# Attention on one Trainium2 core: the second pair of query and key products is moved ahead of the weighted sum, whose two halves become one block

## The chip, the cores and the metric

The program runs on one core of one Trainium2 chip. The metric is the device time in microseconds (us) of one execution; of several executions the median is told. One more execution was taken by the hardware profiler, and all rows below are from it.

## What is computed

A decoder layer on `x` (8 sequences x 256 positions x 128 features, so 2048 tokens): attention with a layer norm ahead, a cross attention of slots with three rounds of a GRU cell, a mixture of 8 experts, each with a residual and a layer norm. The change lies in the first part:

```python
ln_out = (inputs_q - mu) * rsqrt(var + 1e-6) * ln_scale + ln_bias     # 2048 tokens x 128
qkv = einsum('sbh,htk->stbk', ln_out, qkv_kernel)                     # 128 -> 3 x 16 heads x 64
logits = einsum('qbhd,kbhd->bhqk', q, k) / 8                          # causal over the 8 sequences' axis
attn = softmax(where(causal, logits, -1e10))
ctx = einsum('bhqk,kbhd->qbhd', attn, v)
out = einsum('sbk,kh->sbh', ctx, out_kernel)                          # 1024 -> 128
```

## The kernel before

Everything is written by hand for each engine: five blocks (`sync`, `gpsimd`, `tensor`, `vector`, `scalar`), each a straight program, joined by semaphores. Nothing is scheduled by a tool, so the order on PE is the order of the lines from L635 on.

The 2048 tokens are 16 chunks of 128 (`T` = 16), in four groups of `GL` = 4. A loop of 16 steps, `for n in range(T)` (L648 for PE, L1040 for DVE, L1453 for ACT), holds the attention as a software pipeline. In step n, PE does in this order:

- `scores(n + 1)` (L545): 32 products of 32x64, from head pairs' queries `qT` and zero-padded keys `kz`, into PSUM bank 2 or 4 (L560);
- in steps 2 and 6 `turn_tokens`, four transposes (L511);
- `output(n - 1)` (L582): 8 products of 128x128 from `ctxT` and `wo` into bank 7 (L589);
- `project(n + 5, ...[:1])` (L524): query and key of the first head pair of the step, each three products of 128x512 (L517 to L519, high and low parts of the operands), while n + 5 < 16, so in steps 0 to 10;
- `weigh(n, 0)` (L564): 32 small products, the weighted sum of half the heads (L576), which wait for `probs`, `s_free` and `ring_free`;
- `project(n + 5, ...[1:])`: query and key of the second head pair;
- `weigh(n, 1)`: the other 32 small products; the last one raises `pv_full`;
- `values(n + 4)` (L536): two groups of three 128x512 products, in steps 0 to 11.

Steps 11 to 15 project nothing. In 11 to 14 small products for the next part (L597 to L621) stand at that place, and in 12 to 15 both halves of the weighted sum already stand behind each other.

The queries, keys and values go through a ring of three PSUM banks (0, 1, 6). `order` (L272) numbers the users of the ring; `claim` (L501) lets PE write user i only when ACT has freed user i - 3 (`ring_free`), and ACT frees them in the same sequence. In a step the users are q of pair a, k of pair a, q of pair b, k of pair b, and two values. So k of pair b may start once ACT has copied away q of pair a (L1389), and the first value once ACT has copied k of pair a (L1391, L1392).

ACT does in step n: `exponent(n + 1)` (L1401), which waits for DVE's `shifted`, then `keep_heads(n + 5)` (L1386: for each pair one 128x512 copy of q and two 64x512 copies of k), then `context_low(n)` (L1407), which waits for `pv_full`, then `keep_values`.

DVE does in step n: `mask_scores` (L941), `shift` (L949: a maximum, a subtraction), `residual(n - 1)`, `divide` and `turn_blocks` (L955 to L967), `context_high(n)` (L969), which waits for `pv_full`, and then what the step adds: statistics of the context (L1056) in steps 0 to 7, `context_scale` in steps 8 and 9 (L1060, L1063), `first_scale` and `first_norm` in steps 10, 11 and 13.

Of the kernel before, what the change touches and what calls it, by code (L numbers as in the profile page):

```python
# [38 lines left out]
def build(nc, x, ctx_in, ln_scale, ln_bias, qkv_w, out_w, Wq, Wk, Wv, wih, whh, bih, bhh,  # L39
          slot_w, input_w, w_g, c_fc, c_proj, out):  # L40
    with ExitStack() as ctx:
# [6 lines left out]
        def pair_of(chunk):  # L48
            return 2 * (chunk % GL), 2 * (chunk % GL) + 1
# [444 lines left out]
        def _(pe):  # L494
# [6 lines left out]
            def claim(name):  # L501

                wait(pe, ring_free, item[name] - 2)
                return ps[:, ring_bank(name), :]

            def turn_tokens(sg):

                pe.wait_ge(xn_ready, sg + 1)
                bank = claim(f"turn{sg}")
                for g in range(GL):  # L510
                    last = pe.transpose(bank[:, g * P:(g + 1) * P], xn[:, g, :], ident[:, :])  # L511
                last.then_inc(ring_full, 1)

            def exact(bank, lhs, rhs):

                (lhs_hi, lhs_lo), (rhs_hi, rhs_lo) = lhs, rhs
                pe.matmul(bank, lhs_hi, rhs_hi, start=True, stop=False)  # L517
                pe.matmul(bank, lhs_hi, rhs_lo, start=False, stop=False)  # L518
                return pe.matmul(bank, lhs_lo, rhs_hi, start=False, stop=True)  # L519

            def halves(hi, lo, start, size):
                return hi[:, start:start + size], lo[:, start:start + size]

            def project(chunk, pairs):  # L524

                sg = chunk // GL
                tokens = lnT_hi[:, sg % 2, :], lnT_lo[:, sg % 2, :]
                pe.wait_ge(lnT_split, sg + 1)
                for hp in pairs:
                    if sg == 0 and hp % 4 == 0:  # L530

                        pe.wait_ge(w_split, 2 if hp == 0 else 4)
                    exact(claim(f"q{sg}.{hp}"), halves(w_hi, w_lo, hp * P, P), tokens).then_inc(ring_full, 1)
                    exact(claim(f"k{sg}.{hp}"), halves(w_hi, w_lo, (HP + hp) * P, P), tokens).then_inc(ring_full, 1)
# [10 lines left out]
            def scores(m):  # L545
                sg, g = divmod(m, GL)

                pe.wait_ge(ring_free, item[f"k{sg}.{HP - 1}"] + 1)
                if g == 0 and sg < 2:
                    pe.wait_ge(keys_zeroed, 2 * (HP if sg == 0 else len(kz)))  # L550
                if m >= 2:

                    pe.wait_ge(s_free, m - 1)
                    pe.wait_ge(ctx_act, m - 1)
                    pe.wait_ge(ctx_dve, m - 1)
                for hp in range(HP):
                    for q in range(4):
                        rows = slice(QB * q, QB * q + QB)
                        tok = slice(g * P + QB * q, g * P + QB * q + QB)
                        last = pe.matmul(ps[rows, 2 + 2 * (m % 2), 2 * QB * hp:2 * QB * hp + 2 * QB],  # L560
                                         qT[sg % 2][:, hp, tok], keys(sg, hp)[:, :, tok], start=True, stop=True)
                last.then_inc(s_full, 1)

            def weigh(m, half):  # L564

                if half == 0:
                    pe.wait_ge(probs, m + 1)

                    pe.wait_ge(s_free, min(m + 2, T))
                    pe.wait_ge(ring_free, item[f"v{m}.1"] + 1)  # L570
                for hp in range(4 * half, 4 * half + 4):
                    for q in range(4):
                        rows = slice(QB * q, QB * q + QB)
                        for z in range(2):
                            hd = 2 * hp + z
                            last = pe.matmul(ps[DH * z:DH * z + DH, 2 + q, 256 + QB * hp:256 + QB * hp + QB],  # L576
                                             v[rows, m % GL, hd * DH:(hd + 1) * DH], pt[rows, m % 2, hd, :],
                                             start=True, stop=True)
                if half == 1:
                    last.then_inc(pv_full, 1)  # L580

            def output(m):  # L582
                pe.wait_ge(ld_wo, 16)
                pe.wait_ge(ctx_act, m + 1)
                pe.wait_ge(ctx_dve, m + 1)

                wait(pe, o_free, m)
                for hp in range(HP):
                    last = pe.matmul(ps[:, 7, 0:P], ctxT[:, hp, :], wo[:, hp, :], start=(hp == 0), stop=(hp == HP - 1))  # L589
                last.then_inc(o_full, 1)  # L590

            def turn_weights(k):

                pe.wait_ge(ld_small, 16 * 5)
                bank = claim(f"w{k}")
                if k == 0:
                    pe.matmul(bank[:, 0:P], w_nat[:, 1, :], w_nat[:, 0, :], start=True, stop=True)  # L597
                for j in range(1 if k == 0 else 0, 4):
                    last = pe.transpose(bank[:, j * P:(j + 1) * P], w_nat[:, 4 * k + j + 1, :], ident[:, :])
                last.then_inc(ring_full, 1)  # L600
# [47 lines left out]
            for n in range(T):  # L648
                if n + 1 < T:
                    scores(n + 1)  # L650
                if n in (2, 6):
                    turn_tokens((n + 6) // 4)
                if n > 0:
                    output(n - 1)
                if n + 5 < T:
                    project(n + 5, pair_of(n + 5)[:1])
                if n == 11:
                    turn_weights(0)
                    turn_weights(1)
                if n == 12:  # L660
                    for q in range(3):
                        turn_context(q)
                if n == 13:
                    context_keys(1)
                    context_keys(2)
                if n == 14:
                    context_values(0)
                    context_values(1)
                if n == 15:
                    context_values(3)  # L670
                weigh(n, 0)
                if n + 5 < T:
                    project(n + 5, pair_of(n + 5)[1:])
                weigh(n, 1)
                if n + GL < T:
                    values(n + GL)
                if n == 12:
                    turn_context(3)
                    context_keys(0)
                if n == 13:  # L680
                    context_keys(3)
                if n == 14:
                    context_values(2)
# [936 lines left out]
```

## Time and profile before

| | us |
|---|---|
| runs | 509.48, 508.66, 504.25 |
| median of the runs | 508.66 |
| profiled execution | 504.44 |
| its span (first to last instruction) | 502.5 |
| PE busy in the span | 416.4 (83%) |
| DVE busy | 327.5 (65%) |
| ACT busy | 223.9 (45%) |

The profiled execution took 504.44 us, of which 502.5 are the span that the views show and 1.94 lie around it. PE is the matmul side of TensorE and PEld its weight loads; DVE is VectorE, ACT ScalarE, POOL GpSimd. The loop of attention runs from 44.7 to about 186 us, steps 0 to 10 of it to 145.8. Every `pe.matmul` of fp32 operands becomes two loads and two matmuls in the trace, so that the 32 products of a half of the weighted sum are shown as x64.

### The profile page before, as it was taken

How to read it: one execution, taken by the hardware profiler on the slowest of the kernel's cores; microseconds unless marked ns; L12 is line 12 of the kernel's file. 1: busy time of each engine (PE TensorE's matmuls, PEld its weight loads, DVE VectorE, ACT ScalarE, POOL GpSimd, SP SyncE). 2: the span in 40 equal slices, each digit the busy share in tenths (PEclk: the TensorE clock that was granted, in tenths of full speed). 3: DMA queues.
4: the chain of work that ended last, by engine and by line, in shares of the span. 5: the costliest groups of instructions: out<-in, count | busy, mean ns of one | idle time of the engine just before them, and what ended most of it. 6: DMA issues, size and time to landing. Idle time of an engine off the chain costs nothing.

```text
span 502.5 us, 12916 instructions
## 1 busy us (share of the span) xinstructions
PE 416.4 (83%) x5141; PEld 324.9 (65%) x5153; DVE 327.5 (65%) x1040; ACT 223.9 (45%) x523; POOL 140.2 (28%) x173
## 2 busy tenths in 40 slices
PE   4769999999999997799999999975775999889200
PEld 1447787887887783577777777744334999788200
DVE  5545776676798947568898898988883342223154
ACT  3778766666645332455665666431200323322001
POOL 4559100000030001000000000141047777777641
PEclk9999999999999997999999999997657999988755
DMA  6750000000000300000000000001102344431162
GB/s 186 197 168 3 3 4 4 3 3 4 3 5 5 79 10 1 1 1 0 3 1 0 0 0 1 0 2 42 42 12 47 92 99 120 106 94 54 52 167 84
DMA packets 27265, 21.29 MB, mean 42 GB/s; under 512 B 3014, under 2 KB 23628, under 8 KB 27212
## 3 DMA queue, kind: packets, MB, share of 16 engines
q1 hardware_dynamic: 21964, 14.24, 10.0%
q0 software_dynamic: 2560, 5.25, 4.1%
q10 hardware_dynamic: 2688, 1.05, 0.9%
q8 instruction: 39, 0.64, 0.5%
q14 instruction: 14, 0.11, 0.1%
HBM read 13.71 MB, written 6.82 MB: 41 GB/s over the span
## 4 chain that ended last, share of the span: by engine, by line
PE 45%; DVE 20%; POOL 16%; issue 7%; ACT 7%; DMA 3%; SPq 1%; ACTq 0%; DVEq 0%; POOLq 0%
POOL pool_x L456 8%; POOL results L467 8%; PE ps L749 5%; PE ps L750 5%; PE ps L589 4%; PE ps L720 4%; PE ps L517 4%; PE ps L731 3%; PE ps L576 3%; PE ps L519 3%; PE ps L518 3%; PE ps L560 3%; DMA xg<-results 2%; PE ps L787 1%; DVE hot_lo L1273 1%
## 5 line engine op out<-in xcount | busy, mean ns | idle before, releaser
L1575 ACT ACTIVATE hT<-ps 128x640 f32<-128x640 f32 x32 | 22.6, 705 | 76.5 <-PE ps L519 76.2
L456 POOL DMA_INDIRECT pool_x<-x_rows,t_src x40 | 40.2, 1006 | 17.8 <-issue 11.9
L467 POOL DMA_INDIRECT results<-pool_a,t_dst x40 | 39.1, 978 | 12.2 <-issue 12.2
L435 POOL TENSOR_TENSOR wqkv<-wqkv,pool_x 128x256 f32<-128x256 f32 x7 | 5.0, 723 | 132.6 <-DVE wqkv L1133 132.6
L859 PE MATMUL ps<-cpr,hT 128*128 128x128 f32 x280 | 36.0, 293 | 4.8 <-DVE pool_a L1321 4.8
L749 PE MATMUL ps<-w_ih,pool_k 128*128 128x384 f32 x96 | 38.8, 486 | 1.3 <-ACT pool_k L1516 0.7
L750 PE MATMUL ps<-w_hh,pool_a 128*128 128x384 f32 x96 | 38.8, 486 | 0.0
L859 PEld LDWEIGHTS ps<-cpr,hT 128*128 128x128 f32 x280 | 35.0, 208 | 5.6 <-DVE pool_a L1321 5.6
L589 PE MATMUL ps<-wo,ctxT 128*128 128x128 f32 x256 | 32.6, 280 | 0.7 <-DVE ctxT L971 0.7
L498 PE MATMUL ps<-ones_b 128*128 128x512 bf16 x86 | 27.6, 487 | 5.8 <-DMA xg<-in_x 5.8
L517 PE MATMUL ps<-lnT_hi,w_hi 128*128 128x512 f32 x64 | 28.4, 444 | 3.9 <-DVE lnT_lo L933 1.7
L589 PEld LDWEIGHTS ps<-wo,ctxT 128*128 128x128 f32 x256 | 29.8, 191 | 2.2 <-issue 1.1
L576 PEld LDWEIGHTS ps<-pt,pool_v 32*64 32x64 f32 x2048 | 23.7, 130 | 10.7 <-issue 10.4
L1404 ACT ACTIVATE pc<-sc 128x512 f32<-128x512 f32 x16 | 10.1, 631 | 42.4 <-DVE sc L952 42.4
L424 POOL TENSOR_TENSOR ctx_t<-ctx_t,c_r 128x512 f32<-128x512 f32 x4 | 4.5, 1150 | 86.5 <-DVE c_rt L993 86.5
L576 PE MATMUL ps<-pt,pool_v 32*64 32x32 f32 x2048 | 26.9, 224 | 1.2 <-issue 1.2
L720 PE MATMUL ps<-pool_a,pool_x 128*128 128x256 f32 x96 | 25.0, 383 | 2.7 <-ACT pool_a L1502 2.6
L1321 DVE TENSOR_TENSOR pool_a<-ps,t_wt 128x640 f32<-128x640 f32 x7 | 5.8, 825 | 31.8 <-DMA results<-pool_a,t_dst 22.6
L1510 ACT ACTIVATE pool_k<-ps,n_mx 128x256 f32<-128x256 f32 x48 | 22.3, 470 | 9.3 <-DVE n_mx L1099 9.3
L750 PEld LDWEIGHTS ps<-w_hh,pool_a 128*128 128x128 f32 x96 | 18.2, 190 | 12.7
L731 PEld LDWEIGHTS ps<-pool_k 128*128 128x128 f32 x192 | 25.1, 191 | 1.5 <-DVE pool_k L1106 0.3
L731 PE MATMUL ps<-pool_k 128*128 128x129 f32 x192 | 25.4, 275 | 0.1
(267 smaller groups left out, 1065.2 us busy)
## 6 DMA issues: line engine op xcount, KB each, us to landing
results<-zeros SPq DMA_DIRECT2D x4, 512.0 KB, 4.6
cfc<-in_L_ffn_c_fc SPq DMA_DIRECT2D x8, 256.0 KB, 2.8
cpr<-in_L_ffn_c_proj SPq DMA_DIRECT2D x8, 256.0 KB, 3.8
wqkv<-in_L_attn_qkv_kernel SPq DMA_DIRECT2D x6, 256.0 KB, 4.1
xg<-in_x SPq DMA_DIRECT2D x16, 64.0 KB, 2.7
x_rows<-pool_v SPq DMA_DIRECT2D x2, 512.0 KB, 3.2
xg<-results SPq DMA_DIRECT2D x4, 256.0 KB, 5.8
ctx_t<-results ACTq DMA_DIRECT2D x4, 256.0 KB, 6.3
```

The source lines that it names most:

```text
L456: pool.indirect_dma_start(xe[:, c, :], None, x2_rows[:, :], bass.IndirectOffsetOnAxis(t_src[:, c:c + 1], 0)).then_inc(ld_xe[e], 16)
L467: pool.indirect_dma_start(results[:, :], bass.IndirectOffsetOnAxis(t_dst[:, c:c + 1], 0), eo[:, r, j, :], None).then_inc(returned[r], 16)
L498: pe.matmul(ps[:, bank, :], ones_b[:, :], ones_b[:, :].unsqueeze(1).to_broadcast([P, 4, P]), start=True, stop=True)
L517: pe.matmul(bank, lhs_hi, rhs_hi, start=True, stop=False)
L576: last = pe.matmul(ps[DH * z:DH * z + DH, 2 + q, 256 + QB * hp:256 + QB * hp + QB], v[rows, m % GL, hd * DH:(hd + 1) * DH], pt[rows, m % 2 ...
L589: last = pe.matmul(ps[:, 7, 0:P], ctxT[:, hp, :], wo[:, hp, :], start=(hp == 0), stop=(hp == HP - 1))
L720: last = pe.matmul(ps[:, 1, m * 256:(m + 1) * 256], kq[:, (2 * b + m) * P:(2 * b + m + 1) * P], snh[:, b % 4, 0:256], start=True, stop=True)
L731: last = pe.matmul(ps[:, 2, t * 256:t * 256 + D + 1], e_m[:, b % 2, m, t * P:(t + 1) * P], vr[:, b % 2, m, :], start=(m == 0), stop=(m == 1))
L749: pe.matmul(bank[:, 0:3 * D], updT[:, b % 2, t * P:(t + 1) * P], w_ih[:, :], start=False, stop=False)
L750: last = pe.matmul(bank[:, D:4 * D], snh[:, b % 4, 256 + t * P:256 + (t + 1) * P], w_hh[:, :], start=False, stop=True)
L859: last = pe.matmul(ps[:, 6 + bank, col:col + P], hT[:, r, f, j * P:(j + 1) * P], cpr[:, r, f, :], start=(f == 0), stop=(f == FC - 1))
L1575: act.activation(hT[:, r, f, :].rearrange("p (b n) -> p b n", b=2), ps[:, b0:b0 + 2, 0:CAP // 2], ACT.Gelu).then_inc(gelu_done, 1)
```

## The change

In PE's loop, `weigh(n, 0)` moves behind the second `project`. PE then issues both pairs' query and key products behind the output, and both halves of the weighted sum behind them as one block. The work is the same, and the waits are the same ones, asked for at other places.

```diff
@@ -668,9 +668,9 @@
                     context_values(1)
                 if n == 15:
                     context_values(3)
-                weigh(n, 0)
                 if n + 5 < T:
                     project(n + 5, pair_of(n + 5)[1:])
+                weigh(n, 0)
                 weigh(n, 1)
                 if n + GL < T:
                     values(n + GL)
```

PE's program in a middle step before, from the key of pair a to the first value; `lnT` are the tokens, `w` the weights, `pt` the turned probabilities, `pool_v` the values, and the brackets name the semaphores:

```order
L517 MATMUL ps<-lnT_hi,w_hi 128x512 [waits ring_free]
L518 MATMUL ps<-lnT_lo,w_hi 128x512
L519 MATMUL ps<-lnT_hi,w_lo 128x512
L576 MATMUL ps<-pt,pool_v 64x32 [waits ring_free,s_free,probs]
L576 MATMUL ps<-pt,pool_v 64x32 x31
L517 MATMUL ps<-lnT_hi,w_hi 128x512 [waits ring_free,lnT_split]
L518 MATMUL ps<-lnT_lo,w_hi 128x512
L519 MATMUL ps<-lnT_hi,w_lo 128x512
L517 MATMUL ps<-lnT_hi,w_hi 128x512 [waits ring_free]
L518 MATMUL ps<-lnT_lo,w_hi 128x512
L519 MATMUL ps<-lnT_hi,w_lo 128x512
L576 MATMUL ps<-pt,pool_v 64x32 x32
```

The same place in PE's program now:

```order
L517 MATMUL ps<-lnT_hi,w_hi 128x512 [waits ring_free]
L518 MATMUL ps<-lnT_lo,w_hi 128x512
L519 MATMUL ps<-lnT_hi,w_lo 128x512
L517 MATMUL ps<-lnT_hi,w_hi 128x512 [waits ring_free,lnT_split]
L518 MATMUL ps<-lnT_lo,w_hi 128x512
L519 MATMUL ps<-lnT_hi,w_lo 128x512
L517 MATMUL ps<-lnT_hi,w_hi 128x512 [waits ring_free]
L518 MATMUL ps<-lnT_lo,w_hi 128x512
L519 MATMUL ps<-lnT_hi,w_lo 128x512
L576 MATMUL ps<-pt,pool_v 64x32 [waits ring_free,s_free,probs]
L576 MATMUL ps<-pt,pool_v 64x32 x63
L517 MATMUL ps<-w_hi,lnT_hi 128x512 [waits ring_free]
```

The second pair's six products moved up past 32 of the small ones, and with them its key's wait on `ring_free`; the 64 small ones now stand in one piece.

ACT's program in the same step, from the exponent to the low half of the context; it reads the same before and now:

```order
L1404 ACTIVATE pc<-sc 128x512 [waits probs,shifted]
L1389 ACTIVATE pool_a<-ps 128x512 [waits ring_full]
L1391 ACTIVATE pool_k<-ps 64x512 [waits ring_full]
L1392 ACTIVATE pool_k<-ps 64x512
L1389 ACTIVATE pool_a<-ps 128x512 [waits ring_full]
L1391 ACTIVATE pool_k<-ps 64x512 [waits ring_full]
L1392 ACTIVATE pool_k<-ps 64x512
L1409 ACTIVATE ctxT<-ps 128x2x8x32 [waits pv_full]
```

Nothing moved on ACT: the first L1389, which frees q of pair a, still stands behind the exponent, and the exponent behind DVE's `shifted`.

## Rows read from the trace of the kernel before

**Rows 1.** The page: busy time of PE, granted clock in 40 slices.

```profile
PE 416.4 (83%) x5141; PEld 324.9 (65%) x5153; DVE 327.5 (65%) x1040; ACT 223.9 (45%) x523; POOL 140.2 (28%) x173
...
PEclk9999999999999997999999999997657999988755
```

**Rows 2.** Waits, 45 to 145 us: who waited for whom, total, times, longest.

```profile
DVE sc L945 <- PE ps L560: 15.7, 10, 4.8
DVE ctxT L971 <- PE ps L576: 11.0, 9, 1.3
...
PE ps L517 <- ACT pool_p L1389: 0.4, 1, 0.4
```

**Rows 3.** Timeline of PE, step 4 and start of step 9: start, duration, what, count.

```profile
80.99 0.54 PE L560 MATMUL ps<-wqkv,pool_p 128*32 128x64 f32 x24
...
84.14 0.39 PE L518 MATMUL ps<-lnT_lo,w_hi 128*128 128x512 f32 x1
...
85.06 0.40 PE L519 MATMUL ps<-lnT_hi,w_lo 128*128 128x512 f32 x1
85.39 0.86 PE L576 MATMUL ps<-pt,pool_v 32*64 32x32 f32 x64
86.18 0.50 PE L517 MATMUL ps<-lnT_hi,w_hi 128*128 128x512 f32 x1
...
87.76 0.86 PE L576 MATMUL ps<-pt,pool_v 32*64 32x32 f32 x64
88.55 0.50 PE L517 MATMUL ps<-w_hi,lnT_hi 128*128 128x512 f32 x1
...
90.14 0.54 PE L560 MATMUL ps<-wqkv,pool_p 128*32 128x64 f32 x24
...
127.12 0.88 PE L560 MATMUL ps<-pool_k,pool_a 128*32 128x64 f32 x48
```

**Rows 4.** Timeline of PE, step 13: both halves as one block.

```profile
166.37 1.49 PE L576 MATMUL ps<-pt,pool_v 32*64 32x32 f32 x128
167.78 1.13 PE L613 MATMUL ps<-pool_a,w_kq 128*128 128x512 f32 x2
```

**Rows 5.** Timelines of ACT and PEld, step 4.

```profile
84.87 0.58 ACT L1389 ACTIVATE pool_a<-ps 128x512 f32<-128x512 f32 x1
...
86.75 0.19 PEld L517 LDWEIGHTS ps<-lnT_hi,w_hi 128*128 128x128 f32 x1
```

**Rows 6.** Timeline of PE, step 0.

```profile
49.51 0.50 PE L517 MATMUL ps<-lnT_hi,w_hi 128*128 128x512 f32 x1 [0.41 <-ACT pool_p L1389]
...
51.19 0.50 PE L517 MATMUL ps<-w_hi,lnT_hi 128*128 128x512 f32 x1
...
53.12 1.10 PE L560 MATMUL ps<-pool_k,pool_a 128*32 128x64 f32 x64 [0.28 <-ACT ctxT L1409]
```

**Rows 7.** Timelines of ACT, PEld, PE and DVE, step 10.

```profile
141.52 0.58 ACT L1389 ACTIVATE pool_p<-ps 128x512 f32<-128x512 f32 x1
...
142.16 0.19 PEld L517 LDWEIGHTS ps<-lnT_hi,w_hi 128*128 128x128 f32 x1 [0.17 <-ACT pool_p L1389]
...
143.07 0.86 PE L576 MATMUL ps<-pt,pool_v 32*64 32x32 f32 x64
...
144.07 0.65 DVE L971 COPY ctxT<-ps 128x512 f32<-128x512 f32 x1
...
147.73 0.69 DVE L945 TENSOR_TENSOR sc<-ps,mask 128x512 f32<-128x512 f32 x1
```

**Rows 8.** The page: the queue that brings PE's instructions; packets, MB, share.

```profile
q8 instruction: 39, 0.64, 0.5%
```

**Rows 9.** Timeline of PE: two stalls of kind "issue", in steps 11 and 14.

```profile
149.77 1.47 PE L576 MATMUL ps<-pt,pool_v 32*64 32x32 f32 x126
152.21 0.30 PE L576 MATMUL ps<-pt,pool_v 32*64 32x32 f32 x2 [0.97 <-issue]
...
170.59 0.41 PE L560 MATMUL ps<-pool_k,pool_p 128*32 128x64 f32 x10 [0.77 <-issue]
```

## The prediction

> **What bounds the kernel now.** I read the page first. PE is busy for 83% of the span, at a granted clock of nine tenths or more in every slice of attention; the first lower one starts at 188 us, behind the loop [rows 1]. Then the waits of steps 0 to 10: in 100 us PE's matmuls wait twice, for 0.4 and 0.3 us [rows 2, 6], while DVE waits for PE's scores for 15.7 us and for PE's weighted sum for 11.0 us [rows 2]. In these steps PE sets the pace, and a microsecond taken off PE's own sequence comes off the time. Then the timeline of one step: from 80.99 to 90.14, so 9.15 us, without a gap. The scores of step 9 start at 127.12, so five steps take 46.13: 9.15 each, and 0.4 for the transposes of step 6 [rows 3]. From step 10 on it is otherwise. There DVE, with the norms of steps 9 to 11, starts the mask at 147.73 without having waited for PE [rows 7], and what DVE has late arrives at the end.
>
> **What one block saves, steps 1 to 9.** No product is added or removed. What changes is how often PE passes between the wide products and the small ones. Wide products follow each other in 0.23 us, (85.06 - 84.14) / 4. Around a half of the weighted sum more goes by: from the last wide product at 85.06 to the small ones at 85.39 it is 0.33, from these to the next wide one at 86.18 it is 0.79, and the six wide products between the halves then take 1.58, to 87.76 [rows 3]. In the new order the second pair's six stand directly behind the first's, for 6 x 0.23 = 1.38, and the block starts at 85.39 + 1.38 = 86.77. What a block of both halves takes is in the trace, as later steps have it so: from 166.37 to the next operation at 167.78, 1.41 us [rows 4], against 2 x 0.79 = 1.58 for two halves. So the values start at 86.77 + 1.41 = 88.18 and not at 88.55 [rows 3]. That is 0.37 us for a step, and nine steps (1 to 9) give -3.33 us.
>
> **The ring's wait, in the same steps.** The key of pair b now asks for its bank 1.00 us earlier: its weight load stood at 86.75 and would stand at 85.75. It needs the bank of pair a's query, whose copy ACT ends at 84.87 + 0.58 = 85.45 [rows 5]. I take 0.06 us for the signal, the distance from the copy's end at 141.52 + 0.58 = 142.10 to the load at 142.16 in step 10 [rows 7]. The margin is 0.24 us: no wait, cost nothing. Copy and score keep their distance, since the exponent hangs on the scores. Behind this wait on PE stand the weighted sum, `pv_full` and so both context copies; if the margin were gone by d, each of the nine steps would give back d. DVE and ACT wait for PE more than one step's saving, so the shorter step leaves them room.
>
> **Step 0.** Here the wait is in the trace already: the key of pair b starts at 49.51 behind ACT's copy [rows 6]. It will start there again, only the first half no longer hides part of the wait in front of it. The block starts where the second half did, at 51.19 - 0.79 = 50.40, and gives way to the values at 50.40 + 1.41 = 51.81 instead of 51.19, and the six value products and the change to the scores take 1.59 (88.55 to 90.14 [rows 3]): scores at 53.40 instead of 53.12. The 0.62 is partly covered, as the old step waited there for ACT [rows 6]. Cost +0.28.
>
> **Step 10.** DVE is late from step 9, the load of pair b's key waits until 142.16 for the copy, and it will wait until then again, for its 0.17 and the 1.00 by which it is wanted earlier. The block starts at 143.07 in the old count, as the second half did. Its products end 1.49 later [rows 4], at 144.56, and DVE, which began its context copy at 144.07, begins at 144.60. DVE has no idle time from there to the mask at 147.73 [rows 7], so the 0.53 goes through. Cost +0.53. From step 11 on PE's order is as before and only shifted.
>
> **Instructions.** The small products are dense: with their loads 256 instructions in 1.41 us [rows 4]. The page has a queue that brought 39 packets, 0.64 MB, for the 5141 + 5153 instructions of PE [rows 1, 8], so a packet of 16 KB for about 256 instructions with those that only wait. And the trace has PE stalled inside a run of equal instructions, for no engine: 0.97 us two matmuls before the end of the block in step 11, and 0.77 us after 54 of 64 matmuls of the scores in step 14 [rows 9]. Between these stalls stand 502 matmuls, 502 loads and some 20 waits, four times 256. So I read them as the end of a packet whose successor has not come. The second is the kind to be expected: its packet begins 115 instructions into the weighted sum, at 166.37 + 115 x 0.0055 = 167.00, and the next is there at 170.59: 3.6 us. The first packet is nearly the block alone, begins at 149.6 and ends its stall at 152.21: 2.6 us. The time for a packet is bounded by these, 2.6 to 3.6, and perhaps 0.3 more. I take 3.6, by the row whose packet lies as the new ones will.
>
> A step has 226 matmuls, 226 loads and 7 waits: 459. Before, the densest packet holds a half of the weighted sum (0.79), the values (1.59) and most of the scores (0.9), 3.3 us. Two packets began so, 12 instructions into the second half of steps 4 and 9, and ended in scores without a stall [rows 3]. That speaks for less than 3.6, but softly: these begin behind wide products, where what has been fetched and issued can run ahead of what the rows show. Counted back from 152.21 in steps of 256, packets now begin inside the block of steps 2 and 7 (34 instructions in), 3 and 8 (87 in), 4 and 9 (140 in), as 512 - 459 = 53. A packet from 34 in lasts 222 x 0.0055 + 1.59 + 20 x 0.008 = 2.97 us, from 87 in 3.10, from 140 in 3.23. Against 3.6 the stalls are 0.63, 0.50 and 0.37, each twice; the last of step 9 delays scores that DVE takes late anyway. That is +2.63 us. At 2.6 us for a packet it is 0; at 3.9, 1.5 more.
>
> The Trainium skill, "Runtime: NRT & Kernel Launch", section "Instruction fetch mechanics", has PE's instructions arrive in blocks of 16 KiB, fetched while the present one runs, and calls the cost of passing a boundary mostly hidden, since dispatch is slower than the fill. By that rule the term would be 0 and the sum -2.5 us. The stalls of this trace speak against it for packets made of small products.
>
> **The sum.** -3.33 + 0.28 + 0.53 + 2.63 = +0.1 us. Against the profiled execution's own 504.44 us that is 504.5. The three runs have a median of 508.66, 4.2 above the profiled execution, so on their scale the forecast is 508.8: no change that can be measured.
>
> **The rivals.**
>
> *A, the instructions come in time.* The saving of 0.37 a step stands, steps 0 and 10 take 0.8: -2.5 us, 506.2 on the runs' scale. For it: the first stall's 2.6 us, less than any new packet lasts, and the two packets of 3.3 us without a stall. Against it: the second stall.
>
> *B, slower: packets come later than 3.6 us.* Five stalls count; the saving of 2.52 is used up from a packet time of 3.58 us on. At 3.9 the stalls make 4.1 us and the time is +1.6, 510.3. For it: PE's front of issued instructions runs ahead of what the rows show, so the true latency may be above the distance that I read. Against it: the packet of 2.6 us.
>
> *C, the ring's wait comes back in every step.* If the copy's end and the load stand 0.5 us worse than I have it, nine steps lose 0.26 each, 2.3 us, which added to the forecast is +2.4, 511.1. For it: the margin is only 0.24, and step 10 shows the wait itself. Against it: copy and load hang on the same scores, and the steps repeat closely.
>
> **How the numbers follow.** Forecast (within 1.2 us of +0.1) 0.48; A 0.30; B 0.12; C 0.05; something else 0.05. All cases lie within 3 us. A measurement of this kernel can tell about 1%, 5 us, from no change, and that is also how far its three runs lie apart; this scatter is what makes the range wide: 503 to 512. Faster by over 1% would need twice what A saves and so is left to scatter and the unknown: 0.06. Slower by over 1% has B and C closer to it: 0.07. Within 1%: 0.87.
>
> **What would show it.** In the new profile: a step with no stall lasts 8.78 us instead of 9.15; L576 stands as x128 with 1.41 us to the values in steps 1 to 9; the load of pair b's key shows no wait for L1389 in steps 1 to 9 and one of 1.4 us or more in step 0 and 1.2 us in step 10; stalls of kind "issue" of 0.4 to 0.6 us stand in the scores of steps 3, 4, 5, 8 and 9, after 10, 36 and 63 matmuls; DVE's idle time before the context copy in step 10 is 0.5 us. The forecast is wrong if no such stalls appear (A), if they are above 0.9 us (B), or if L517 waits for ACT in the middle steps (C); and if the granted clock falls below full in attention, for which nothing in the rows speaks, since the blocks of steps 12 to 15 already stand in slices at nine tenths or more.

## The result, and the profile after

The changed kernel takes 511.24 us, the median of 6 runs (509.45 to 512.81); the kernel before, on the same chip, takes 506.19 us (6 runs, 504.25 to 509.48). The ratio is 1.0108, with a 95% interval from 1.0075 to 1.0142: slower by 5.05 us. The forecast was no change, +0.1 us. Its 508.8 us was 0.1 above the 508.66 of the three runs shown ahead of it; more runs of the kernel before have put that median 2.5 us lower, so what was to be explained is 5.05 us and not 2.4.

The profiled run of the changed kernel took 510.88 us, with a span of 508.6 (before: 504.44 and 502.5). These lines of its page answer to [rows 1]; in the third each digit is a slice of 12.7 us:

```profile
PE 417.5 (82%) x5153; PEld 327.7 (64%) x5153; DVE 327.6 (64%) x1040; ACT 224.2 (44%) x523; POOL 140.1 (28%) x173
...
PEclk9999999999998987999999999997557999988755
```

PE is busy for as long as before, to 0.3%: no work has come in, most of what has come in is idle time. And the clock shows something that [rows 1] did not have: an 8 in the 13th and in the 15th slice, at 153 to 165 us and 178 to 191 us, inside attention.

The waits from 45 to 145 us, against [rows 2] (who waits for whom: total, times, longest; "issue" means that the engine waited for nothing that the profile shows):

```profile
DVE ctxT L971 <- PE ps L576: 11.5, 9, 2.3
PEld ps L576 <- issue: 7.4, 14, 1.2
...
PE ps L576 <- issue: 3.2, 3, 1.1
...
PE ps L517 <- ACT pool_p L1389: 2.1, 2, 1.4
```

The third line did not exist. Up to 145 us PE now stands still three times inside the weighted sum itself, for no engine, 3.2 us together; a fourth time follows at 147. Its places are in the timeline of PE (start, duration, what, count, idle time before it). First a step in which the block goes through, step 4, against [rows 3]:

```profile
81.58 0.54 PE L560 MATMUL ps<-wqkv,pool_p 128*32 128x64 f32 x24
...
87.31 0.39 PE L519 MATMUL ps<-lnT_hi,w_lo 128*128 128x512 f32 x1
87.62 1.49 PE L576 MATMUL ps<-pt,pool_v 32*64 32x32 f32 x128
89.04 0.50 PE L517 MATMUL ps<-w_hi,lnT_hi 128*128 128x512 f32 x1
...
90.62 0.54 PE L560 MATMUL ps<-wqkv,pool_p 128*32 128x64 f32 x24
```

One block of 128, the values 89.04 - 87.62 = 1.42 us after its start. And these are the pieces of the block in steps 1, 5, 6, 10 and 11:

```profile
59.27 1.44 PE L576 MATMUL ps<-pt,pool_v 32*64 32x32 f32 x123
61.83 0.31 PE L576 MATMUL ps<-pt,pool_v 32*64 32x32 f32 x5 [1.12 <-issue]
...
96.39 1.17 PE L576 MATMUL ps<-pt,pool_v 32*64 32x32 f32 x96
98.52 0.47 PE L576 MATMUL ps<-pt,pool_v 32*64 32x32 f32 x32 [0.96 <-issue]
...
109.16 0.32 PE L576 MATMUL ps<-pt,pool_v 32*64 32x32 f32 x10 [1.08 <-issue]
...
143.61 0.50 PE L517 MATMUL ps<-lnT_hi,w_hi 128*128 128x512 f32 x1 [0.64 <-ACT pool_p L1389]
...
147.00 0.47 PE L576 MATMUL ps<-pt,pool_v 32*64 32x32 f32 x32 [1.32 <-issue]
...
155.53 0.30 PE L576 MATMUL ps<-pt,pool_v 32*64 32x32 f32 x2 [1.06 <-issue]
```

Four stalls are new, 1.12, 0.96, 1.08 and 1.32 us; the one of step 11 was there before [rows 9]. They stand where a packet of 256 instructions ends. From the 123rd product of step 1 to the 96th of step 5 there are 4 x 459 instructions, 9 for the transposes of step 2, less 53 (246 into the block, then 193): 1792, which is 7 x 256. From step 5 to step 10 it is 5 x 459 + 9 = 2304 = 9 x 256.

**Where the time is**, from the starts of the scores in both timelines. The columns are the step, its length before and after, the difference, and what stands there (us):

```
step   before   after    diff
 0      8.39     8.68    +0.29   key of pair b waits for its bank
 1      9.18    10.16    +0.98   stall 1.12
 2      9.54     9.15    -0.39
 3      9.15     8.77    -0.38
 4      9.15     9.04    -0.11   slower in the scores
 5      9.14     9.90    +0.76   stall 0.96
 6      9.55    10.48    +0.93   stall 1.08
 7      9.15     8.76    -0.39
 8      9.14     8.77    -0.37
 9      9.15     9.21    +0.06   slower in the scores
10      9.50    11.25    +1.75   key's wait 0.64, stall 1.32
sum   101.04   104.17    +3.13
```

Four of the nine steps 1 to 9 are 0.37 to 0.39 shorter, as forecast. The three with a stall lose two to three times that: in step 1 the length is 1.39 above a step without a stall (8.77), for a stall of 1.12, so that starting again costs 0.2 to 0.3 more than the idle time shown. From the scores of step 11 to the last transposes behind the attention (L632) another 48.67 us go by, and before 45.49: +3.2. Nothing of the program changed there; what did, but for 0.1 us more of stall in step 11, is the clock. This view of windows gives the granted clock as the third column from the right (1.00 is 2.4 GHz, 0.50 is 1.2); the first two rows are of the changed kernel, the last, by itself, is of the one before at the same microseconds (some 4 us further on in its program):

```profile
156.00:160.00 4.00, 4.00 (x71) 2.91 (x70) 3.17 (x10) 1.65 (x3) 0.00 (x0) 0.57 0.02 4
...
182.00:188.00 6.00, 4.98 (x60) 4.70 (x58) 1.58 (x4) 0.76 (x2) 0.00 (x0) 0.72 0.00 0
```

```profile
156.00:160.00 4.00, 4.00 (x152) 3.79 (x152) 3.65 (x8) 2.22 (x5) 0.00 (x0) 1.00 0.01 4
```

The first stretch begins right behind the stall of 1.06 us in step 11. What it costs is seen on the same products, the values and the scores behind that stall, from their first product to the outputs that follow; after and before:

```profile
155.75 0.51 PE L517 MATMUL ps<-w_hi,lnT_hi 128*128 128x512 f32 x1
...
159.91 2.05 PE L589 MATMUL ps<-wo,ctxT 128*128 128x128 f32 x16
```

```profile
152.44 0.50 PE L517 MATMUL ps<-w_hi,lnT_hi 128*128 128x512 f32 x1
...
155.06 2.05 PE L589 MATMUL ps<-wo,ctxT 128*128 128x128 f32 x16
```

They take 4.16 us instead of 2.62. The second stretch lies right behind a wait of 1.02 us for DVE in step 15. The same group of 16 output products, in the timelines of PE after and before:

```profile
183.26 3.54 PE L589 MATMUL ps<-wo,ctxT 128*128 128x128 f32 x16 [1.02 <-DVE ctxT L971]
```

```profile
178.50 2.02 PE L589 MATMUL ps<-wo,ctxT 128*128 128x128 f32 x16 [0.74 <-DVE ctxT L971]
```

About one half of the loss in this profile is therefore stalls and the key's wait, and the other is two stretches at the lower clock. How much of the second belongs to the change, the repeated profiles below have to say.

### The profile page after: what moved, and what is told of

The parts are those of the page before. It is cut to its first block, busy times and chain, and to the rows that moved or that the text cites. A ratio compares the mean times of both kernels' runs of the same rounds, so it can differ in the third digit from the quotient of the medians.

```text
span 508.6 us, 12928 instructions
## 1 busy us (share of the span) xinstructions
PE 417.5 (82%) x5153; PEld 327.7 (64%) x5153; DVE 327.6 (64%) x1040; ACT 224.2 (44%) x523; POOL 140.1 (28%) x173
## 4 chain that ended last, share of the span: by engine, by line
PE 49%; DVE 16%; POOL 16%; issue 8%; ACT 6%; DMA 3%; SPq 1%; ACTq 0%; DVEq 0%; POOLq 0%
POOL pool_x L456 8%; POOL results L467 8%; PE ps L589 5%; PE ps L750 5%; PE ps L749 5%; PE ps L576 4%; PE ps L517 4%; PE ps L720 4%; PE ps L731 3%; PE ps L518 3%; PE ps L519 3%; PE ps L560 3%; PE ps L748 2%; DMA xg<-results 1%; PE ps L787 1%
## 5 line engine op out<-in xcount | busy, mean ns | idle before, releaser
L589 PE MATMUL ps<-wo,ctxT 128*128 128x128 f32 x256 | 34.0, 289 | 1.0 <-DVE ctxT L971 1.0
L589 PEld LDWEIGHTS ps<-wo,ctxT 128*128 128x128 f32 x256 | 31.2, 199 | 2.5 <-issue 1.3
L517 PE MATMUL ps<-lnT_hi,w_hi 128*128 128x512 f32 x64 | 27.3, 427 | 5.5 <-ACT pool_p L1389 2.1
L576 PEld LDWEIGHTS ps<-pt,pool_v 32*64 32x64 f32 x2048 | 22.7, 130 | 11.9 <-issue 11.7
L576 PE MATMUL ps<-pt,pool_v 32*64 32x32 f32 x2048 | 25.1, 225 | 6.0 <-issue 6.0
L1404 ACT ACTIVATE pc<-sc 128x512 f32<-128x512 f32 x16 | 10.1, 631 | 43.6 <-DVE sc L952 43.6
L750 PEld LDWEIGHTS ps<-w_hh,pool_a 128*128 128x128 f32 x96 | 18.2, 190 | 12.7
L945 DVE TENSOR_TENSOR sc<-ps,mask 128x512 f32<-128x512 f32 x16 | 11.0, 691 | 23.1 <-PE ps L560 23.0
```

The costliest lines, as they stand in the source:

```text
L750: last = pe.matmul(bank[:, D:4 * D], snh[:, b % 4, 256 + t * P:256 + (t + 1) * P], w_hh[:, :], start=False, stop=True)
```

## The experiments

My theory after the comparison: the new order gives its saving, but wherever a packet of PE's instructions is used up within the dense block, PE stands until the next has come; with 459 instructions to a step that meets steps 1, 5, 6 and 10. The rival: the order itself is bad in those steps, or everywhere, by waits between the engines. None of the kernels below leaves work out.

**four_steps and six_steps: the change in part of the steps.** `four_steps` has the new order where the stalls stood, `six_steps` in the other six of steps 1 to 10, with (2, 3, 4, 7, 8, 9) in the first line; step 0 keeps the old order in both:

```
+                merged = n in (1, 5, 6, 10)
+                if not merged:
+                    weigh(n, 0)
                 if n + 5 < T:
                     project(n + 5, pair_of(n + 5)[1:])
+                if merged:
+                    weigh(n, 0)
```

> The new order in steps 1, 5, 6 and 10 only, the old one elsewhere. In the profile of the changed kernel the four stalls of kind issue inside L576 (1.12, 0.96, 1.08, 1.32 us) stand in just these steps, after 123, 96, 118 and 96 of 128 matmuls. Theory packets (PE's instructions come in packets of 256, and a packet that starts in the wide products and ends inside the dense block is used up before its successor has come): all four stalls stay, at the same counts, each worth about 1.3 us with the 0.2 us that PE needs to start again; 5.3 - 3 x 0.37 + 0.5 for step 10's ring wait = +4.7 us against before, 510.9 on the scale of its six runs (506.2). Rival order (the block or the early key costs something in every step, in all about 0.5 us each over eleven steps): +2 us. Rival clock (most of the loss is the granted clock that fell at 156 and 181 us): stalls stay, and the time depends on whether the dips come again.

> The new order in steps 2, 3, 4, 7, 8 and 9 only. Packets: no stall inside any L576 of steps 0 to 10; two small ones of 0.2 to 0.4 us in the scores that follow steps 3 and 8; six steps save 0.37 each: -2.2 + 0.7 = -1.5 us against before, 504.7. Rival order: six times 0.5, +3 us, 509.2. Rival clock: like packets if no dip of the clock shows between 45 and 188 us.

Measured: `four_steps` 509.92 us against 505.81, ratio 1.0065 [1.0031, 1.0098]; `six_steps` 505.77 against 505.81, ratio 1.0008 [0.9987, 1.0029]. The timelines say why. In `six_steps` the first product of the weighted sum that waits for "issue" comes in step 11, where it did before; steps 3, 7 and 8 take 8.78, and from the scores of step 0 to those of step 11 it is 100.23 us, 0.8 less than before. That is half of the 1.5 expected, since steps 5 and 9 take 9.69 and 9.33, and the medians show no difference at all. In `four_steps` it is 104.67, 3.6 more. Two steps with one order differ by over a microsecond with their place in the program, and the rival falls.

One thing was off: step 5 of `four_steps` has no stall and takes 8.77, though its packet ends after the same 193 instructions. The other three stall at the same products as in the changed kernel, for 1.09, 1.34 and 1.33 us.
```profile
59.00:59.25 0.25, 0.25 (x2) 0.00 (x0) 0.22 (x2) 0.23 (x2) 0.00 (x0) 1.00 0.34 66
...
96.00:96.25 0.25, 0.25 (x3) 0.04 (x1) 0.25 (x1) 0.25 (x1) 0.00 (x0) 1.00 0.24 66
```

```profile
94.00:94.25 0.25, 0.25 (x5) 0.25 (x4) 0.25 (x1) 0.00 (x0) 0.00 (x0) 1.00 0.35 66
```

A share of 0.34 of 16 engines for 0.25 us is 1.36 us of one engine, and 0.24 is 0.96; [rows 8], with 39 packets in 0.5% of 16 engines' span, give 1.0 us each on average. In the changed kernel the transfers began at 59.23 and 96.19 (windows of 0.02 us place them, and that at 59.22 has a share of 4.25, so the whole 1.36 us), and PE went on at 61.83 and 98.52: 2.6 and 2.3 us from the start of the transfer to the first product, 1.2 and 1.4 from its end. In `four_steps` the transfer for step 5 began at 94.03, and the product that stalled in the changed kernel comes at about 99.4, five microseconds later. The packet that runs out in the block begins behind the scores of its step, whose last products end at 91.7 and 93.6: the transfer of its successor began 4.5 us after that in the one kernel and 0.4 in the other. What starts a transfer stays open.

**four_steps_shifted: the same program, its instructions 100 places further.** 200 repeated waits for a semaphore that is set anyway, at the very start of PE's program, make 100 instructions where one stood:

```
-            pe.wait_ge(ones_ready, 1)
+            for _ in range(200):
+                pe.wait_ge(ones_ready, 1)
```

> The same four steps as in four_steps, and 100 instructions on PE that only wait for a semaphore long raised, at the program's start, where PE waits for the tokens anyway. They move the packets' ends by 100 instructions: in the blocks of steps 1, 5, 6 and 10 they then stand after 147, 94, 138 and 94 instructions instead of 246, 193, 237 and 193. Packets: the four stalls are gone, and that of step 11 too; -3 x 0.37 + 0.5 and the first time no worse: about -0.6 us against before, 505.6, so some 5 us faster than the same kernel without the 100. Rival order and rival clock: no different from four_steps but for what the 100 cost at the start, 0 to 2 us.

This is the decisive one. Its blocks, from the timeline of PE:

```profile
62.38 1.49 PE L576 MATMUL ps<-pt,pool_v 32*64 32x32 f32 x128
...
99.02 1.49 PE L576 MATMUL ps<-pt,pool_v 32*64 32x32 f32 x128
108.84 1.49 PE L576 MATMUL ps<-pt,pool_v 32*64 32x32 f32 x128
```

None of these blocks has a stall, nor has that of step 10 or 11. From scores 0 to scores 11 it is 101.11 us instead of 104.67: the same order, data and waits between engines, 3.6 us less. The whole does not show it: 508.75 us against 505.81, ratio 1.0063 [1.0039, 1.0087], which cannot be told from the 1.0065 of `four_steps`, where some 5 us less were expected. The added instructions hold up the start by as much as the stalls cost: the scores of step 0 stand at 48.22, and at 44.73 in the kernel before. (In this profile of `four_steps` they stand at 46.14, late by a stretch at the lower clock from 38.1 to 41.5 us, so that the spans of the profiles, 506.2 and 509.3, flatter the shift.) What the experiment shows is in the stalls and the step times.

**after_shifted: the whole change, shifted by the same 100.** The edit is the last one on top of the change.

> The changed kernel with 100 instructions that only wait, at PE's start. In the blocks of steps 1 to 10 the packets then end after 147, none, 191, 244, 41, 94, 138, 191 and 244, 41, 94 instructions (steps 1, 2, 3, 4, 5, 6 (94), 7 (138)...; counted out: step 1 147, step 3 191, step 4 244, step 5 41 with step 6 94, step 7 138, step 8 191, step 9 244, step 10 41 or 94). Theory packets: the stalls leave steps 1, 5, 6 and 10 and stand in steps 4 and 9 at 244, and in 3 and 8 at 191 if 191 is late enough; 2.6 to 5 us of them. The start costs 3.5 us, as it did in four_steps_shifted (the scores of chunk 1 began at 48.2 and not at 44.7). From there to step 11 it takes 101 to 104 us. Rival order: the same step times as in the change, with 0.96 to 1.32 us of idle in steps 1, 5, 6, 10.

Measured 514.44 us (4 runs) against 506.52, ratio 1.0149 [1.0074, 1.0224]. The stalls moved, to steps 2, 3, 7 and 8; I had counted the steps one too far in the expectation, the counts within the block are as stated. Two of them in the timeline of PE:

```profile
74.96 0.47 PE L576 MATMUL ps<-pt,pool_v 32*64 32x32 f32 x33 [1.48 <-issue]
...
85.26 0.31 PE L576 MATMUL ps<-pt,pool_v 32*64 32x32 f32 x6 [1.11 <-issue]
```

They stand 95 and 122 products in, 190 and 244 instructions, and steps 1, 5, 6, 10 and 11 have none. From scores 0 to scores 11 it is 104.64 us, as unshifted (104.17). This shift does not help the whole change: with 53 places of advance per step the boundaries are spread over the block, and with either start four of the eleven fall late in it.

**halves_apart: the products in the new place, the block in two.** Behind both projections one half, three of the six value products, the other half, the other three:

```
-                weigh(n, 0)
                 if n + 5 < T:
                     project(n + 5, pair_of(n + 5)[1:])
+                weigh(n, 0)
+                if n + 5 < T:
+                    values(n + GL, (0,))
                 weigh(n, 1)
-                if n + GL < T:
+                if n + 5 < T:
+                    values(n + GL, (1,))
+                elif n + GL < T:
                     values(n + GL)
```

> The second pair's products ahead of the weighted sum in all of steps 0 to 10, as in the change, but the halves of the sum kept apart by one group of values (sum, first value, sum, second value), so no dense block. Packets: no stalls of kind issue in steps 0 to 10, no saving either; the ring's wait in steps 0 and 10 costs 0.3 + 0.5: +0.8 us, 507.0. Rival order (the early key is what costs): as slow as the change, 511.

Measured 513.42 us (4 runs) against 505.81, ratio 1.0163 [1.0123, 1.0202]: no faster than the change itself, and far from what I expected. Steps 3 to 5 and 7 to 9 take 9.2 to 9.35. Step 4 of its timeline shows the two halves and their passages:

```profile
87.97 0.86 PE L576 MATMUL ps<-pt,pool_v 32*64 32x32 f32 x64
88.76 0.50 PE L517 MATMUL ps<-w_hi,lnT_hi 128*128 128x512 f32 x1
...
89.66 0.86 PE L576 MATMUL ps<-pt,pool_v 32*64 32x32 f32 x64
90.45 0.50 PE L517 MATMUL ps<-w_hi,lnT_hi 128*128 128x512 f32 x1
...
91.41 0.54 PE L560 MATMUL ps<-wqkv,pool_p 128*32 128x64 f32 x24
```

The passages are the old ones: 0.79 for a half and 0.33 from the last wide product, at 89.33, to the next, as in [rows 3]; from the last value product, at 91.01, to the scores it is 0.40, where one block has 0.31. So the 0.37 of the change belongs to the one block, with its fewer passages, and not to the place of the projections. What the new place costs stays: the key's wait is there in step 0 and in step 10 (1.41 and 1.30 us), and in step 10 a stall of 0.91 follows, 12.57 us for the step, with a stretch at the lower clock behind it. Step 6 has a stall of 0.33. A block of 64 is no protection.

**block_between: one block, but between the two projections.** The halves are joined in the old place of the first:

```
                 weigh(n, 0)
+                weigh(n, 1)
                 if n + 5 < T:
                     project(n + 5, pair_of(n + 5)[1:])
-                weigh(n, 1)
```

> Both halves of the weighted sum together, but behind the first pair's products and ahead of the second pair's, in steps 0 to 10: one passage less between wide and small, and the second key asked for late, so that no wait of the ring is added. Packets, by the time that one lasts: one stall, in step 6 (a packet ends 250 instructions into the block and begins 6 ahead of it), 1.3 to 1.6 us; 10 x 0.37 saved: -2 us against before, 503.8. Packets, by the place where the change showed them (a packet's end 190 or more into the block): also steps 5 and 10 at 206, +2.5 us more, 506.5. Rival order (the wide products in one row, or the block in itself): if the early key was the cost, this one is faster by 3.5 us or more; if the block, as slow as the change.

Measured 509.29 us against 506.52, ratio 1.0062 [1.0023, 1.01], where I expected a gain. The stalls are gone from steps 1 to 10, also the one that I expected in step 6. Another wait, which I had not counted, took their place in every step; ACT and then PE around the end of step 4, from their timelines:

```profile
89.95 0.60 ACT L1389 ACTIVATE pool_a<-ps 128x512 f32<-128x512 f32 x1 [1.11 <-PE ps L519]
...
91.87 0.60 ACT L1409 ACTIVATE ctxT<-ps 128x512 f32<-128x512 f32 x1
```

```profile
92.72 0.54 PE L560 MATMUL ps<-wqkv,pool_p 128*32 128x64 f32 x24 [0.73 <-ACT ctxT L1409]
```

Pair b's products now come last, ACT copies query and key of them before it gets to the context, and the next scores wait 0.73 us for that. The steps take 9.6.

**Four repeated profiles: before_again, after_again, before_third, after_third.** One execution each, the two kernels unchanged, on two chips.

> The kernel before once more, for its profile: steps 1 to 10 take the same time to 0.1 us (101.0 from the scores of step 0 to those of step 11), stalls inside L576 of step 11 and L560 of step 14. Theory clock: whether a stretch at the lower clock shows between 145 and 188 us varies from execution to execution, and with it the time by 1 to 2 us a stretch.

> The changed kernel once more, for its profile. Packets: stalls of kind issue inside L576 in the same steps 1, 5, 6, 10 and 11, after the same counts. Theory clock: lower stretches between 145 and 188 us again, as PE's idle time in steps 10 and 11 is again there, but not at the same microseconds.

> The kernel before, a third profile, to count stretches at the lower clock between 45 and 190 us: so far none and one, in steps 10 to 11. If these stretches belong to idle time of PE, this kernel shows 0 or 1 and the change 1 or 2; each makes the loop 1.2 to 1.7 us longer.

> The changed kernel, a third profile: stalls inside L576 in steps 1, 5, 6, 10 and 11 again; one or two stretches at the lower clock between 45 and 190 us; without them steps 0 to 10 take 104.2 us as in the first.

With the two profiles that stood at the start (us; "lower" counts stretches below full clock between 45 and 190 us; "to 11" goes from scores 0 to scores 11, and "rest" from there to the last L632):

```
kernel before   run 504.44   to 11 101.04   rest 45.49   lower 0
before_again        506.99         101.08        47.14         1
before_third        505.45         101.17        45.44         0
kernel after    run 510.88   to 11 104.17   rest 48.67   lower 2
after_again         512.09         107.69        45.43         2
after_third         507.23         105.11        44.71         1
```

The stalls of steps 1, 5, 6 and 10 repeat at the same products: they are 0.84, 0.96, 0.81 and 1.31 us in after_third, and 1.02, 0.94, 1.08 and 1.86 in after_again. That of step 11, which was expected too, does not: in both repeats its block stands as x128, though the boundary is at the same place. So here too the place alone does not decide. The stretches of lower clock wander. In after_third the one there is lies in step 10, which takes 12.74:

```profile
144.00:149.00 5.00, 3.69 (x94) 2.79 (x80) 2.62 (x16) 2.37 (x5) 0.00 (x0) 0.68 0.01 3
```

In after_again one lies in step 0, which takes 10.09 instead of 8.68, and one across the end of step 10. The kernel before has one too, in before_again, and its rest is 1.7 us longer by it. From scores 0 to the last L632 the three profiles of the kernel before have 146.5, 148.2 and 146.6 us, those of the changed one 152.8, 153.1 and 149.8: 147.1 and 151.9 on average, and 4.8 of the 5.05 us lie here. Of these 3.1 are the table's, from a stretch of a profile in which the clock was full throughout, and the rest comes from the lower clock: (5 - 1) / 3 stretches more in a profile, at 1.4 to 1.7 us each, is about 2 (3.1 and 2 are 5.1, as near to 4.8 as these profiles agree among themselves). The split is an estimate, good to about 1 us: the rest of after_third, without a stretch and without the stall of step 11, is 0.7 shorter than before. That the stalls bring the stretches on is likely. The fourteen profiles here, of all kernels, have 13 stretches between 45 and 190 us, of 3.4 us each, and 12 of them begin within 1.2 us of the end of an idle time of PE of 0.7 us or more; but most such idle times have no stretch behind them (five of seven in the first profile of the changed kernel), and no run here changes the idle time alone.

**query_first: ACT frees the bank earlier.** The change, and ACT copies the first pair's query ahead of the exponent:

```
+                if n + 5 < T:
+                    keep_first_query(n + 5)
                 if n + 1 < T:
                     exponent(n + 1)
                 if n + 5 < T:
-                    keep_heads(n + 5)
+                    keep_heads(n + 5, False)
```

> The changed kernel, with ACT's copy of the first pair's query ahead of the exponent instead of behind it, so that the bank for the second pair's key is free without DVE's chain. Theory ring (my terms of 0.28 and 0.53 for steps 0 and 10): PE's waits for L1389 in steps 0 and 10 (1.41 and 0.64 us) are gone, step 0 takes 8.4 instead of 8.68, step 10 is 0.6 to 0.9 shorter; the stalls of kind issue in steps 1, 5, 6, 10 and 11 stay; about 1 us faster than the change, 510.3. Theory front (the fetch of a packet is held back while PE's front of instructions stands at the second key's wait): the wait is over 0.2 to 0.3 us earlier in steps 1, 5 and 6, and the stalls there are shorter by that much; 2 us faster than the change. Rival: the exponent, 0.6 us later in every step, makes probabilities or the context late, and steps 1 to 9 get longer than the change's 8.77.

Measured 507.89 us against 504.91, ratio 1.005 [1.0025, 1.0075]: of the change's 1.08% half is gone (by intervals that just meet). The key's wait has left steps 0 and 10, as the theory had it (8.18 instead of 8.68, and 10.1 instead of 11.25). The stalls stay: 0.84, 1.18, 0.80 and 1.19 us. That they would be shorter did not come out; after_third has the same sizes without the edit. Behind the stalls of steps 5 and 11, at 98.8 to 102.3 and 156.9 to 160.3 us, this profile again has stretches of lower clock.

**seven_steps_query: what the experiments point to.** The new order in steps 0, 2, 3, 4, 7, 8 and 9, with the early query copy in those steps, and the old order in the rest:

```
+                merged = n in (0, 2, 3, 4, 7, 8, 9)
+                if not merged:
+                    weigh(n, 0)
                 if n + 5 < T:
                     project(n + 5, pair_of(n + 5)[1:])
+                if merged:
+                    weigh(n, 0)
...
+                early = n in (0, 2, 3, 4, 7, 8, 9)
+                if early:
+                    keep_first_query(n + 5)
                 if n + 1 < T:
                     exponent(n + 1)
                 if n + 5 < T:
-                    keep_heads(n + 5)
+                    keep_heads(n + 5, not early)
```

> The changed order in steps 0, 2, 3, 4, 7, 8, 9 alone, the old one in 1, 5, 6, 10, and in the seven steps ACT copies the first pair's query ahead of the exponent. Same computation. Theory (packets that run out inside the block make the stalls; steps 1, 5, 6 and 10 are the ones where they do): no stall of kind issue inside L576 in steps 0 to 10, step 0 at 8.2 us, steps 2, 3, 7, 8 at 8.8, scores of step 0 to scores of step 11 in 100.0 us, as against 101.04 before, and a time 0.5 to 1 us under the kernel before: ratio 0.998 to 0.999, which the measurement can hardly tell from 1. Rival (the earlier query copy holds up the exponent, and so the context, by its 0.6 us each time): the steps take 9.0 and more, and the ratio is 1.002 or above.

Measured 503.45 us (12 runs, 502.5 to 505.43) against 505.52 (17 runs), ratio 0.9952 [0.9927, 0.9977]: faster than both kernels. Its row from 45 to 145 us (a window as above), with PE idle for 2 us of the 100 and the clock full:

```profile
45.00:145.00 100.00, 98.03 (x2494) 80.16 (x2487) 72.62 (x176) 65.34 (x117) 10.99 (x10) 1.00 0.01 3
```

From scores 0 to scores 11 it takes 100.00 us, the number expected, with no stall inside L576 before step 11, and L632 comes at 190.77, 0.5 us earlier than in the first profile of the kernel before. The measured gain is 2.1 us, twice the upper end of what was expected. I take the rest to be stretches of lower clock that the kernel before has in part of its runs, but there is only one profile of this version, and it has none. The same steps with ACT's old order were not run, so the shares of the two parts of its edit are not measured.

## Why the prediction was wrong where it was

These steps held:

- *What bounds the kernel*: up to step 10 PE's own sequence sets the time, in both kernels.
- *What one block saves.* Forecast 8.78 us for a step; steps 3, 7 and 8 take 8.77, 8.76 and 8.77. The block's 1.41 was measured as 1.42.
- *The ring's wait in the middle steps.* None of steps 1 to 9 has it, so the margin of 0.24 us held and rival C does not count.
- *Step 0.* +0.28 forecast, +0.29 measured, with the key at 49.60 behind a wait of 1.41.
- *The stalls' cause.* PE does stand at the ends of packets of 256 instructions. That the Trainium skill ("Runtime: NRT & Kernel Launch", section "Instruction fetch mechanics") calls this cost mostly hidden was set aside in favour of [rows 9], and rightly: moving a program by 100 instructions took the stalls of steps 1, 6, 10 and 11 away, and 3.6 us up to step 11.

**The step that failed is the list of packets in the term for the instructions.** I looked for packets that *begin* inside the block, 34, 87 and 140 instructions in, and put their ends and so the stalls into the scores of steps 3, 4, 5, 8 and 9, at 0.63, 0.50 and 0.37. Measured there were nothing at 34, 0.26 us in step 4 and 0.43 in step 9 at 87, and no stall in the scores of steps 3, 5 and 8. The packets that matter are those that *end* inside it, 246, 193, 237 and 193 in, in steps 1, 5, 6 and 10. The same count that gave 34, 87 and 140 has them on the list. The prediction leaves them out without a reason, and so puts their stalls at nothing. They begin before the block and contain slow, wide products, and by its rule, a packet's time as the sum over what it contains against a fixed 3.6 us, they are long enough: that of step 5 lasts from 91.7 to the 96th product at about 97.5. What the rule lacks is that the successor's transfer can start late. It does. At each new stall it started 2.3 to 2.6 us before PE went on, but in step 5 it was 4.5 us, and in step 10 (138.9 to 144.68) 5.8 us, after the packet then in use had begun. The two stalls of [rows 9] show the same in the trace before: the transfers started at 149.52 and 167.82, 2.7 and 2.8 us before the products at 152.21 and 170.59. So what made 2.6 us of the one packet and 3.6 of the other was when the transfer started, and neither is the time of a packet in general.

So the term of 2.63 us was, by the table, -0.37 wanted and +0.98, +0.76, +0.93 got in steps 1, 5 and 6, which is 1.35 + 1.13 + 1.30 = 3.8; another 0.26 + 0.43 = 0.7 in steps 4 and 9; and in step 10 the stall took 1.47, since the step lasts 9.78 in both shifted kernels, with the key's wait (0.71 and 0.69) and no stall in the block, and 11.25 here. Together 5.9, over twice the term. With the rest as forecast, but for step 10's wait at the 0.28 by which 9.78 is above 9.50, it is -3.33 + 0.28 + 0.28 + 5.9 = +3.1, the table's 3.13.

- *Step 10.* Forecast +0.53 from the wait; the wait was there (0.64 on PE, 1.07 on its weight load). DVE's idle time before the context copy, forecast at 0.5, is 1.98 in the timeline, of which the stall explains 1.5: in `four_steps_shifted`, without it, it is 0.43. There DVE comes to the next mask 11.99 us after the scores of step 10 (139.55 to 151.54) and in the kernel before 11.46, so that on DVE, for which it was worked out, the 0.53 held; PE's step is only 0.28 longer.
- *The clock.* That "nothing in the rows speaks" for a fall in attention was the other miss. It fell in all three profiles of the changed kernel, and the forecast had no term for it. This is the second part of the 5.05 us, about 2. The prediction names such a fall as a sign of being wrong, but gives it no price. The old profile could hardly warn of it: it has idle times of PE of 0.7 to 1 us from step 11 on [rows 9] and no fall behind them.
- *Rivals.* B had the sign and the mechanism, stalls above 0.9 us, and a price of +1.6. It got a chance of 0.12, with its five stalls in the places of the forecast. A and C did not occur.
- *The scale.* The range for the median rested on three runs of 504.25, 508.66 and 509.48; the kernel before has medians of 504.91 to 506.52 in the five comparisons here. Since the forecast was given as a difference of +0.1 on a base that was too high, its 508.8 lies nearer to the measured 511.24 than its reasons do. That 511.24 lies inside 503 to 512 is owed to the width of the range and to that base. Within 1% of the kernel before had a chance of 0.87 and slower by more than 1% one of 0.07, and the latter came, at 1.08%.

## What to carry to other kernels

Joining two groups of small products into one saved what the timeline said, 0.37 us each time, and lost it at places that only a count of instructions shows: where a stretch of PE's program uses up 256 instructions quickly, mark every boundary that falls in or just behind it, those that begin before it too, and decide step by step. An order that is right in seven steps can be wrong in the four others, so try a part of a change before dropping it. And a price for PE standing still in the midst of dense work should have a second term for the clock.

## What the hardware showed that was not expected

- From the start of a packet's transfer to its first product at a stall it is 2.3 to 2.6 us (59.23 to 61.83, 96.19 to 98.52), of which the transfer takes 1.0 to 1.4; the start came 0.4, 4.5 and 5.8 us after the packet then in use had begun in the three cases looked at.
- After a stall PE loses another 0.2 to 0.3 us: step 1 is 1.39 longer than a step without one, for an idle time of 1.12.
- 100 instructions that only wait, at the start of PE's program, put its first product from 5.87 to 11.76 us.
- The granted clock fell to 0.5 (1.2 GHz) for 3.4 us at a time in the midst of attention, in three of three profiles of the changed kernel and one of three of the kernel before, at other places each time, at a cost of 1.4 to 1.7 us.
